# Attention over four positions by pairs of tiles with fp32 operands, and another order of units in the attention on the context

### Which function is being tuned?

```python
x = x + _L0_ffn_ref(_layernorm(x), ...)                # experts; its combination runs in the changed stage
x = x + _L1_attn_ref(_layernorm(x), weight_qkv, weight_proj)
x = x + _L1_xattn_ref(_layernorm(x), ctx_2048, ctx_2048)

def _L1_attn_ref(x, weight_qkv, weight_proj):          # seq = 4 positions, batch = 512
    qkv = x.reshape(-1, hidden) @ weight_qkv.T         # 16 query heads, 4 key and value heads of 32
    ...
    scores = jnp.where(causal, jnp.einsum('bhqd,bhkd->bhqk', q, k) * scale, -jnp.inf)
    attn = jnp.einsum('bhqk,bhkd->bhqd', jax.nn.softmax(scores, axis=-1), v)
    return (attn @ weight_proj.T).reshape(seq, batch, hidden)

def _L1_xattn_ref(query, key, value):                  # 4 batches of 512 rows, 16 heads of 32, causal
    ...                                                # in chunks of 256 keys, a running softmax
```

### Which lines change?

`phase_d` is written anew. The weights stay fp32 and are used as they are; the transposed inputs are fp32 as well, and each projection is one product where it was three. Mean, centring and variance are three passes of ScalarE; the product with rstd moves behind the projection, into the copy of its result. Scores, shares and sums are made for two tiles at a time, with a masked score (-1e30) for the shorter one; there is no loop, and `picked` has three buffers where it had two. ScalarE also makes the moments that `phase_e` needs, and GpSimd its rstd. In `phase_e` the statistics at the start are gone, and the units are worked through by pairs of tiles (heavy with light, two blocks with three blocks), the two tiles of a pair in turn; buffers of queries, maxima and totals go from 2 to 4, `vt` from 1 to 2.

```diff
 phase_d
-        wq_hi = sb("d_wq_hi", [P, EC, QKV], F32R)
-        wq_lo = sb("d_wq_lo", [P, EC, QKV], F32R)
+        wq = sb("d_wq", [P, EC, QKV])
+        wo = sb("d_wo", [P, EC, E])
...
+                def center(n):
...
+                    nc.scalar.activation(xc[:, n % 2], core.x[:, t], ACT.Identity, scale=-1.0 / E, accum_out=neg_mean[:, t:t + 1]).then_inc(mean_done, 1)
+                    act.wait_ge(mean_done, n + 1)
+                    nc.scalar.activation(xc[:, n % 2], core.x[:, t], ACT.Identity, bias=neg_mean[:, t:t + 1]).then_inc(xc_done, 1)
+                def variance(n):
...
+                    nc.scalar.activation(square[:, 0], xc[:, n % 2], ACT.Square, scale=E ** -0.5, accum_out=var[:, t:t + 1]).then_inc(var_done, 1)
...
+                        nc.scalar.activation(qkv[:, n, 2 * half:2 * half + 2, :], bank[2 + half][:, 0:HALF].rearrange("p (g n) -> p g n", g=2),
+                                             ACT.Identity, scale=core.rstd[:, t:t + 1]).then_inc(qkv_done, 1)
...
-                            last = matmul3(nc, bank[2 + 2 * (s % 2) + half][:, 0:HALF], xt_hi[:, s % 2, e], xt_lo[:, s % 2, e],
-                                           wq_hi[:, e, cols], wq_lo[:, e, cols], start=e == 0, stop=e == EC - 1)
+                            last = nc.tensor.matmul(bank[2 + half][:, 0:HALF], xt[:, n % 2, e], wq[:, e, HALF * half:HALF * (half + 1)],
+                                                    start=e == 0, stop=e == EC - 1)
...
+                for p in range(PAIRS):                  # TensorE
+                    a = 2 * p
+                    if a + 2 < NT:
+                        products(a + 2)
+                    if a + 3 < NT:
+                        x_transpose(a + 3)
+                        products(a + 3)
+                    attn_transpose(a)
+                    if a + 4 < NT:
+                        x_transpose(a + 4)
+                    output(a)
+                    attn_transpose(a + 1)
+                    output(a + 1)
...
+                for p in range(PAIRS):                  # VectorE
+                    a = 2 * p
+                    if a + 3 < NT:
+                        combine(a + 3)
+                    if p > 0:
+                        add(a - 2)
+                    steps.then_wait(scores(a))
+                    steps.then_wait(scores(a + 1))
+                    shift(p)
+                    if p > 0:
+                        add(a - 1)
+                    if a + 4 < NT:
+                        combine(a + 4)
+                    shares(p)
+                    values(a)
+                    values(a + 1)
+                add(NT - 2)
+                add(NT - 1)
 phase_e
-        dve_stats, pool_stats, rstd_ready = core.norm_stats("e")
...
+        PAIRS = ((0, 3), (1, 2))
+        TILES = [b * TPB + i for b in range(NB) for pair in PAIRS for i in pair]
+        ORDER = [(b * TPB + i, g) for b in range(NB) for pair in PAIRS for g in range(NG) for i in pair]
...
-            return (1, 2, 4, 4)[u // NG % TPB]
+            return (1, 2, 4, 4)[ORDER[u][0] % TPB]
```

More of the change, by code:

```diff
@@ L1733, in phase_d @@
+        xc = sb("d_xc", [P, 2, E])
+        xt = sb("d_xt", [P, 2, EC, P])
+        qkv = sb("d_qkv", [P, NT, KVH, GD])
+        prod = sb("d_prod", [P, 2, SQ, E])
+        score = [sb(f"d_score{n}", [P, 2, 2 * n + 2, H]) for n in range(2)]
+        top = sb("d_top", [P, 2, H])
+        diff = sb("d_diff", [P, 2, SQ, H])
+        prob = sb("d_prob", [P, 2, SQ, H])
+        total = sb("d_total", [P, 2, H])
         attn = sb("d_attn", [P, 2, E])
-        at_hi = sb("d_at_hi", [P, 2, EC, P], F32R)
@@ L1735, in phase_d @@
[L1735 to L1736 removed]
+        at = sb("d_at", [P, 2, EC, P])
+        picked = sb("d_picked", [P, RING, TOPK, E])
         loaded = [sem(f"d_loaded{n}") for n in range(2)]
[L1739 to L1741 removed]
@@ L1742, in phase_d @@
[L1742 to L1745, removed]
+        picked_done, combined = [sem(f"d_picked{n}") for n in range(RING)], sem("d_combined")
+        mean_done, xc_done, var_done = sem("d_mean_done"), sem("d_xc_done"), sem("d_var_done")
@@ L1752, in tile_at, with xt_bank @@
+        e_shifted, e_ready = sem("d_e_shifted"), sem("d_e_ready")
         def tile_at(n):
             return n // SQ + TPB * (n % SQ)
[L1755 to L1771, removed]
+        def xt_bank(n):
+            return bank[n % 2]
@@ L1773, in phase_d, with at_bank, o_bank, by_chunk @@
+        def at_bank(n):
+            return bank[4 + n % 2]
+        def o_bank(n):
+            return bank[6 + n % 2]
+        def by_chunk(a):
+            return a.rearrange("p (c n) -> p c n", c=EC)
+        def by_head(a):
+            return a.rearrange("p (g j d) -> p g j d", g=KVH, j=QPK)
         with nc.Block() as block:
@@ new lines, in next_root @@
+                def next_root(c):
+                    pool.wait_ge(e_var_done, SQ * (c + 1))
+                    nc.gpsimd.tensor_scalar(core.rstd[:, c:NT:TPB], e_var[:, c:NT:TPB], D / E, D * LN_EPS, ALU.mult, ALU.add).then_inc(e_shifted, 1)
+                    pool.wait_ge(e_shifted, c + 1)
+                    nc.gpsimd.tensor_tensor(core.rstd[:, c:NT:TPB], core.rstd[:, c:NT:TPB], core.neg_half[:, 0:SQ], ALU.pow).then_inc(e_ready, 1)
+                for n in range(2):
+                    nc.gpsimd.memset(score[n][:, 0, 2 * n + 1], MASKED).then_inc(masked, 1)
@@ L1800, in _ @@
+                gather(0)
+                gather(1)
+                for n in range(NT):
+                    root(n)
+                    if n + 2 < NT:
+                        gather(n + 2)
+                    if n in (8, 12):
+                        next_root(n // 4 - 2)
+                next_root(2)
+                next_root(3)
+                pool.wait_ge(e_ready, TPB)
             @block.scalar
             def _(act):
-                for n, (hi, raw) in enumerate(((wq_hi, wq_raw), (wo_hi, wo_raw))):
-                    act.wait_ge(loaded[n], 16)
-                    nc.scalar.copy(hi[:], raw[:]).then_inc(w_hi_done, 1)
@@ L1813, in evacuate, with take_qkv @@
+                def take_qkv(n):
+                    t = tile_at(n)
+                    act.wait_ge(rstd_ready, n + 1)
                     act.wait_ge(qkv_ps, n + 1)
                     for half in range(2):
[L1815 to L1821, removed]
@@ new lines, in _ @@
+                center(0)
+                take_xt(0)
+                variance(0)
+                center(1)
+                take_xt(1)
+                variance(1)
+                take_qkv(0)
+                center(2)
+                variance(2)
+                take_qkv(1)
+                take_xt(2)
+                for p in range(PAIRS):
+                    a = 2 * p
+                    if p > 0:
+                        take_at(a - 1)
+                    if a + 3 < NT:
+                        center(a + 3)
+                    if p > 0:
+                        next_stats(a - 2)
+                    if a + 3 < NT:
+                        variance(a + 3)
+                    if a + 2 < NT:
+                        take_qkv(a + 2)
+                    if a + 3 < NT:
+                        take_xt(a + 3)
+                    exponentials(p)
+                    if p > 0:
+                        next_stats(a - 1)
+                    if a + 4 < NT:
+                        center(a + 4)
+                        variance(a + 4)
+                    if a + 3 < NT:
+                        take_qkv(a + 3)
+                    take_at(a)
+                    if a + 4 < NT:
+                        take_xt(a + 4)
@@ L1849, in x_transpose, with products @@
                     last.then_inc(xt_ps, 1)
-                def products(c, s):
-                    n = c * SQ + s
+                def products(n):
                     pe.wait_ge(xt_done, n + 1)
-                    pe.wait_ge(qkv_done, n * 2 + 2)
+                    if n == 0:
+                        pe.wait_ge(loaded[0], 16)
+                    else:
+                        pe.wait_ge(qkv_done, 2 * n)
                     for half in range(2):
-                        cols = slice(HALF * half, HALF * (half + 1))
@@ L1989, in _, with scores @@
-                combine(0)
-                combine(1)
-                for s in range(SQ):
-                    normalize(0, s)
-                    if s + 2 <= SQ:
-                        combine(s + 2)
-                    xt(0, s)
-                for c in range(TPB):
-                    for s in range(SQ):
-                        back(c, s, c + 1 < TPB)
-                    tail(c, SQ - 1)
+                def scores(n):
+                    s = n % SQ
+                    dve.wait_ge(qkv_done, 2 * n + 2)
+                    query = qkv[:, n, :, 0:QPK * D].rearrange("p g (j d) -> p g j d", j=QPK)
+                    for m in range(s + 1):
+                        key = qkv[:, n - s + m, :, QPK * D:(QPK + 1) * D]
```

(101 more changed lines are left out.)

361 lines of the change are left out of this document (152 added, 209 removed).

### What did one profiled run look like?

One profiled execution on the slowest core, in us unless ns is written; L12 is line 12 of the kernel. 1 busy time (PEld: TensorE's weight loads), 2 busy tenths in 40 slices (PEclk: granted clock), 3 DMA queues, 4 the chain that ended last, 5 costly groups with the idle time before them and its releaser, 6 DMA issues. The chain is left out here.

```text
span 2127.7 us, 34501 instructions
## 1 busy us (share of the span) xinstructions
PE 1742.8 (82%) x11180; PEld 1447.8 (68%) x11180; DVE 1326.3 (62%) x2507; ACT 711.6 (33%) x1807; POOL 1061.0 (50%) x1003
## 2 busy tenths in 40 slices
PE   5999994868949999999994465566999999489895
PEld 4777773647948999999994455544666676377773
DVE  6565667774215565656564698874666665567775
ACT  3333447531102333232322111112556455344331
POOL 4555664306769998889302754302332421465540
PEclk9999997979979999999997788775899987799997
DMA  8951002014556777677444543202000000200000
GB/s 287 393 209 36 21 26 76 9 50 171 208 175 207 254 237 238 224 237 236 155 133 161 148 119 89 59 0 81 2 2 2 1 2 1 100 1 21 16 20 25
DMA packets 105792, 235.62 MB, mean 111 GB/s; under 512 B 12848, under 2 KB 17584, under 8 KB 105520
## 3 DMA queue, kind: packets, MB, share of 16 engines
q1 hardware_dynamic: 72400, 132.50, 18.0%
q0 software_dynamic: 28160, 92.30, 13.8%
q10 hardware_dynamic: 5088, 8.84, 1.1%
HBM read 133.46 MB, written 100.14 MB: 110 GB/s over the span
## 5 line engine op out<-in xcount | busy, mean ns | idle before, releaser
L1607 PE MATMUL bank<-r_up_hi,r_xt_hi 128*128 x508 | 182.2, 359 | 10.2 <-POOL r_down_lo L1543 10.2
L1793 POOL DMA_INDIRECT d_picked<-y_slots,c_slot_i x96 | 104.9, 1093 | 139.7 <-POOLq L109 112.3
L1609 PE MATMUL bank<-r_up_lo,r_xt_hi 128*128 x508 | 171.4, 337 | 0.0
L1608 PE MATMUL bank<-r_up_hi,r_xt_lo 128*128 x508 | 171.1, 337 | 0.0
L2179 ACT ACTIVATE e_prob<-bank,e_neg_top 128x128 f32<-128x128 f32 (+3 forms) x256 | 132.2, 523 | 104.8 <-DVE e_neg_top L2333 95.6
L2333 DVE TENSOR_REDUCE e_neg_top<-bank 128x2 f32<-128x256 f32 (+3 forms) x128 | 104.6, 823 | 88.6 <-PE bank L2241 87.7
L1674 DVE TENSOR_TENSOR r_ht_lo<-bank,r_ht 128x128 fp32r<-128x128 f32 x127 | 37.1, 292 | 163.6 <-ACT r_ht L1566 163.6
L1118 POOL DMA_INDIRECT x_slots<-c_xn,c_slot_i x96 | 94.1, 980 | 82.5 <-DVE c_slot_i L1364 53.6
L2251 PE MATMUL bank<-ident,e_prob 128*128 128x128 f32 x640 | 116.3, 307 | 16.7 <-DVEq L2324 7.4
L1540 POOL TENSOR_TENSOR r_up_lo<-r_up_raw,r_up_hi 128x1536 fp32r<-128x1536 f32 x32 | 111.9, 3498 | 0.0
L1566 ACT CAST r_ht<-bank 128x256 fp32r<-128x256 f32 x127 | 47.3, 373 | 180.3 <-PE bank L1617 180.3
(11 more groups left out here) (397 smaller groups left out, 5502.0 us busy)
## 6 DMA issues: line engine op xcount, KB each, us to landing
r_rows<-x_slots SPq DMA_DIRECT2D x127, 256.0 KB, 3.3
y_slots<-r_y SPq DMA_DIRECT2D x127, 256.0 KB, 2.3
x_slots<-c_zeros SPq DMA_DIRECT2D x15, 2048.0 KB, 19.0
r_up_raw<-in_wg_all_dram POOLq DMA_DIRECT2D x32, 384.0 KB, 4.3
r_up_raw<-in_wu_all_dram POOLq DMA_DIRECT2D x32, 384.0 KB, 4.9
r_down_raw<-in_wd_all_dram POOLq DMA_DIRECT2D x32, 256.0 KB, 5.3
r_down_raw<-in_wd_all_dram POOLq DMA_DIRECT2D x64, 128.0 KB, 5.9
rounded_context<-a_w_raw ACTq DMA_DIRECT2D x16, 256.0 KB, 2.0
```

The lines of the kernel that those rows point to most:

```text
L1607: nc.tensor.matmul(out, xt_hi[:, u.slot(2), c], hi, start=c == 0, stop=False)
L1608: nc.tensor.matmul(out, xt_lo[:, u.slot(2), c], hi, start=False, stop=False)
L1609: last = nc.tensor.matmul(out, xt_hi[:, u.slot(2), c], up_lo[:, k, c, :].rearrange("p a n -> p (a n)"), start=False, stop=c == EC - 1)
L1793: nc.gpsimd.indirect_dma_start(out=picked[:, n % 2, k], out_offset=None, in_=routing.y_slots, in_offset=bass.IndirectOffsetOnAxis(ap=routi ...
```

### How fast was the old version?

| what | value |
|---|---|
| median of 3 runs | 2126.79 us |
| the profiled execution: own time, span | 2129.47 us, 2127.7 us |
| mean granted TensorE clock | 0.89 |
| busy over the span: PE, DVE, ACT, POOL | 82%, 62%, 33%, 50% |
| attention over four positions: load of its weights issued, last VectorE work | 1146.6 us, 1458.8 us |
| attention on the context: first maximum, last probabilities | 1475.2 us, 1815 us |
| 1240 to 1270 us: PE, DVE, ACT, POOL busy, granted clock | 17.16, 28.83, 4.18, 13.13 us, 0.77 |
| 1300 to 1330 us: the same | 18.73, 28.50, 4.26, 13.82 us, 0.89 |
| 1670 to 1720 us: the same | 45.21, 35.46, 28.50, 21.04 us, 1.00 |
| 1720 to 1770 us: the same | 49.39, 27.25, 22.25, 10.57 us, 0.67 |
| 1120 to 1420 us, DVE: d_xn L1923, moments L1919, weight splits L1904 | 8.8, 2.9, 3.4 and 2.3 us busy |
| DVE idle before the first weight split | 14.5 us, ended by ACT d_wq_hi L1804 |

### What did the forecast say?

VectorE was taken to bound attention over four positions: 67 us less work, about 8 us gained at the start, less 20 us of waits, 55 us; with 12 us from attention on the context, 2060 us was predicted, range 2030 to 2098 us.

### Faster or slower?

The edit saved 4.1% of the run time.

The changed kernel takes 2040.33 us (median of 4 runs, 2037.4 to 2043.81), against 2127.78 us before. The ratio is 0.9589, with a 95% interval of 0.9566 to 0.9613: 87 us less. The prediction said 2060 us, in a range of 2030 to 2098 us.

The account below looks back on a forecast made before the run.

Parts of the forecast that it names:

- VectorE sets the pace of the first stage: Attention over four positions: VectorE is busy 28.8 and 28.5 us in two 30 us stretches, TensorE 17.2 and 18.7 us.
- about 67 us of work: Attention over four positions: VectorE loses about 62 us of statistics, splits and normalization, and about 5 us of small operations.
- 8 us gained at the start: Start of attention over four positions: combine no longer waits for weights (14.5 us), first scores wait for cold products; about 8 us.
- 20 us of added waits of VectorE for fp32 products: Attention over four positions: light pairs, 18 us on VectorE, wait for TensorE, which needs 19 to 24 us a pair; 20 us.
- the bound of 0.8 us: Attention over four positions: an fp32 product of 384 columns costs at most 0.8 us, scaled by columns from 0.27 us.
- The other side: Attention over four positions: TensorE at half clock, eight pairs take 360 us against 313 us, kernel near 2165 us; slower 0.05.
- 12 us from light units filling gaps of heavy ones: Attention on the context: alternating light with heavy units fills waits for TensorE; 16 light units at 0.75 us, 12 us.
- the 1.45 us chain of the lightest units: Attention on the context: light units' maxima stand 1.45 us apart, two to a unit, each after 1.02 us waiting for TensorE.

### Why was the prediction right in its sign and range, and low in its gain?

The kernel went from 2127.78 to 2040.33 us, where 2060 us was predicted (2030 to 2098). Two causes carry the 87 us. In the attention over four positions VectorE has 61.3 us less to do (243.9 to 182.6 us busy), and the stage takes 70.6 us less, of which 11.2 us are lost again behind it. In the attention on the context, working through two tiles in turn shortens the stage by 35.1 us (337.2 to 302.1 us); with the old order of units put back, and nothing else, it took 343.2 us and the kernel 2075.47 us (0.975 of the kernel before, where the changed kernel stands at 0.959). Most of that second gain goes with the clock: TensorE was at 1.2 GHz for 94.6 us of the stage before and for 26.3 us after.

**VectorE sets the pace of the first stage: right.** The prediction took about 67 us of work off it by adding up the statistics, splits, normalization and small operations; added up over the groups of instructions it is 66.2 us (253.1 to 186.9 us), and 61.3 us of busy time, as neighbouring records overlap. When idle work was put back on VectorE, 48.7 us of busy time, the stage grew by 32.7 us. So this is the pace, but not one for one: a third of such work falls into waits that VectorE has anyway. By that share the 61.3 us account for 41 of the stage's 70.6 us (an estimate); the other 30 us come with the rewriting as a whole, and no run takes them apart. One part of it can be seen: the first scores stand 48.7 us behind the load of the weights and not 75.0 us, with four tiles combined by then and not six.

**8 us gained at the start, because the combination no longer waits for the weights: the term was mis-sized.** VectorE's idle time ahead of the first scores fell by 1.9 us only (31.9 to 30.0 us). The first combination starts only 5.3 us earlier after the load of the weights (13.5 instead of 18.8 us), since the gathered rows are not there yet. VectorE then waits for the third tile's rows: GpSimd issues them behind the first tile's root, which needs that tile's variance. VectorE's waits for gathers rose from 11.7 to 38.6 us. Issuing the third tile's gathers ahead of that root, and each later tile's one step earlier, shortened the stage by 7.1 us.

**20 us of added waits of VectorE for fp32 products: the term failed.** From the first scores on, VectorE's idle time did not grow by 20 us but fell by 7.4 us (36.5 to 29.0 us). With three fp32r products in place of each fp32 product TensorE had 24.5 us less to do, and the stage was only 4.9 us shorter (the kernel took 2036.41 us). VectorE's waits for the output projection went from 20.5 us before to 14.1 us after. An fp32 product of 384 columns takes 0.64 us at 2.4 GHz in the trace, below the bound of 0.8 us that was used. The Trainium skill, "FP8 and Floating Point Precision", section "TensorE Precision Notes", counts four passes through the array for true FP32; as an estimate from that, 4 times 384 columns at 2.4 GHz are 0.64 us, and the trace agrees.

**The other side, TensorE falling to half clock under fp32 products, did not come.** From the first scores on, the granted clock of the stage is 0.94, where it was 0.78 before; with three fp32r products it is 0.87. TensorE was busy for 78% of that stretch after the change, for 61% before, and for 69% with three fp32r products.

**What the sum did not have: 11.2 us behind the stage.** The change gives GpSimd the roots of the next normalization, so that its last operation ends at 1395.0 us, behind all others. Then its drain, an instruction at the end of the block, takes 7.9 us, and no engine starts work of the next stage before it is over. Before the change the same drain (8.8 us) began at 1380.2 us and ended 70 us ahead of the stage's end. With the roots moved to the start of the next stage, the gap fell from 12.0 to 2.5 us and the kernel took 2028.44 us (0.950 of the kernel before).

**12 us from light units filling gaps of heavy ones: a step that failed, in size and in place.** A unit of this stage is one tile and four heads; the four tiles of a batch have one, two, three and four blocks of keys, and the new order takes one-block and four-block units in turn, then two-block and three-block units. The stage gave 35.1 us, and the tiles of one and of four blocks gave none of it: they took 150.3 us before and 154.6 us after. The tiles of two and three blocks went from 186.9 to 147.5 us. With only these two in turn, the stage was already 29.7 us shorter than in the old order (313.5 against 343.2 us). The prediction looked at the 1.45 us chain of the lightest units, and read a TensorE busy 45 to 49 of 50 us as nearly full elsewhere. The 49 us stand in a stretch with a granted clock of 0.67, and the prediction has no term for the clock in this stage. The Trainium skill, "Trainium Kernel Development and Optimization", section "Performance Expectations", calls matmul busy time a bad metric, as matmuls are pipelined. This case agrees in so far as TensorE was busy for 94.7% of the stage before, and the stage still became a tenth shorter with the same instructions; its busy time shrank from 319.2 to 290.3 us.

What the prediction left out is the clock, and by the bounds worked out below it is most of this gain. TensorE was at 1.2 GHz for 94.6 us of the stage before, 76.2 us of them in the middle tiles, and for 26.3 us after (3.4 us in the middle tiles); with the old order put back it was 105.2 us. In both kernels with the old order the clock falls behind the four one-block units of the second, third and fourth batch, and the two-block units that come next bear it. TensorE was busy for 95.6% of the 13.7 us ahead of the first of these falls, and for 91.6% of the 58.4 us behind the next rise, in which the clock held. In the changed kernel there is one fall after the start of the stage, of 3.4 us. The Trainium skill, "TensorE: Matmul & The Clock Gate", section "HAM oscillation — how this bites in real kernels", puts such falls down to short gaps between groups of matmuls; TensorE's busy share in this trace, higher ahead of the fall than where the clock held, does not bear that out. What in the one-block units brings the clock down stays open.

How much the 68.3 us less at 1.2 GHz are worth can be bounded. If TensorE alone set the time, at twice the clock they would take half, so the gain is at most 34 us. With the old order put back, the first two three-block units of the second batch were at 1.2 GHz and took 8.32 and 6.72 us, and the same two of the third batch at full clock took 5.42 and 4.71 us: 4.9 us for 13.7 us at 1.2 GHz. At that price it is 25 us. So, as an estimate from these units, 25 to 34 of the 35.1 us go with the clock. A part is left that the clock can't explain: the third batch took 82.3 us before, 10.2 of them at 1.2 GHz, and 76.0 us after with none. Twice the speed would give back 5.1 of these 6.3 us. What inside a unit gives the rest, the single set of score banks or the copies of the transposed probabilities, was not tried and stays open. The figures for the old order are those of one execution of each kernel; in the changed kernel and four more that keep its order of units, the stage took 301.6 to 303.7 us, 26.3 to 28.7 us of them at 1.2 GHz.

The range held by luck, because the errors had different signs: 23 us too little for the order of units and 27 us too little for VectorE's waits after the first scores, against 11 us of gap that had not been seen, 6 us each too much for the start and for VectorE's work, and 4.5 us more in the rest of the kernel. Without the last four (the gap, the start, the work and the rest) the kernel would have ended near 2010 us by this account, below the range.

### What carries over to other kernels?

Before giving an engine the last bit of work of a stage, look at what that engine must do to leave it: GpSimd's drain of 8 us was free as long as it had nothing to do at the end, and cost 8 us with one root of four columns there. Where an engine is relieved, expect the work that was its own to come back at less than its size (here 32.7 of 48.7 us), and look at which transfer it will wait for next. When units are worked through in turn, look first at where the clock was at 1.2 GHz before, and behind which units it fell: here that was worth more than the gaps of the smallest unit, and a TensorE that is busy all the time can be one at half clock.

### What did the runs show of the hardware?

- GpSimd's drain at the end of a block took 7.9 to 8.8 us in the attention over four positions in every run. In the changed kernel it began 65 us after the last gather had been issued (1330.1 and 1395.2 us), though a gather lands within 6.9 us. So it doesn't wait for the data of the gathers.
- In the old order of the attention on the context, the clock fell to 1.2 GHz behind four one-block units in a row in the second, third and fourth batch (at 1573.2, 1655.2 and 1737.1 us before; at 1523.1, 1615.3 and 1697.2 us with the old order put back), though TensorE was busy for 95.6% of the 13.7 us ahead of the first fall. In the changed kernel there was one fall of 3.4 us after the start.
- Three-block units took 8.32 and 6.72 us, 13.7 us of these 15.0 us at 1.2 GHz, where the same units of the next batch took 5.42 and 4.71 us at 2.4 GHz. Half the clock cost 0.36 us for each us spent at it, not 0.5.
- An fp32 product shows as two records of the same line. At full clock the records of 384 columns stand 0.32 us apart, so a product takes 0.64 us, where three fp32r products of 384 columns stand 0.17 us apart, 0.52 us together.
